# A transformer layer on one Trainium2 core: SBUF start addresses of weights and transposed activations moved by gaps

## The chip, the cores and the metric

The kernel runs on one core of one Trainium2 chip. The metric is device time in microseconds (us), the median of several executions. Before the change it is 925.29 us (three runs, 924.96 to 925.52). Engines in the rows below: PE is TensorE's matmul, PEld its weight load, DVE is VectorE, ACT is ScalarE, POOL is GpSimd.

## The reference

The input is 16 sequences of 512 rows of 256 numbers (fp32). Two blocks follow each other: one with linear attention and an MLP, one with a ternary feed-forward layer. Cut to what matters:

```python
def _linear_attention(x, qkv_w, qkv_b, out_w, out_b):
    qkv = (x @ qkv_w + qkv_b) ...            # 256 -> 768, 16 heads of 16
    qf = elu(q) + 1.0; kf = elu(k) + 1.0
    kv = einsum('bhnd,bhne->bhde', kf, v)
    y_num = einsum('bhnd,bhde->bhne', qf, kv)
    y_den = maximum(einsum('bhnd,bhd->bhn', qf, sum(kf, axis=2)), 1e-6)
    return (y_num / y_den) @ out_w + out_b

def _L0_attn_ref(src, ...):
    x = src + _linear_attention(_layer_norm(src, g1, be1), qkv_w, qkv_b, out_w, out_b)
    h = gelu(_layer_norm(x, g2, be2) @ w1 + b1)          # 256 -> 1024
    return x + h @ w2 + b2                               # 1024 -> 256

def _L0_ffn_ref(x, W1, b1, W2, b2):
    Wq = clip(round(W / (mean(abs(W)) + 1e-5)), -1, 1)   # both weights become -1, 0, 1
    return relu(x @ Wq1.T + b1) @ Wq2.T + b2             # 256 -> 1024 -> 256

x = _layernorm(x + _L0_attn_ref(x, ...))
x = _layernorm(x + _L0_ffn_ref(x, ...))
```

## The kernel before

All large products are made from split operands. An fp32 tile is cut into a high part (`_h`, rounded to the type float32r) and a low part (`_l`, the rest), and a product is summed in PSUM from three passes: high by high, high by low, low by high (`split_product`). Where the weight is ternary (`fq1`, `fq2`) it needs no low part, and two passes do.

A matmul has a stationary operand, 128 columns that are loaded into the array first (the weight load, PEld), and a moving operand of 128 to 512 columns that streams through it. Which tile plays which part differs by stage. In a profile row, `pH<-x1T_h,w_h` names the output, then the moving tile, then the stationary one.

The program has two phases, each a loop over the 16 sequences.

The attention phase (`attention_step`) does per sequence: the k and v projection, 24 matmuls with `wqkv` moving (512 columns) and a slice of `xT` stationary; the q projection, 12 matmuls with `xT` moving and `wqkv` stationary; transposes; the small fp32 products of the attention state; and the output projection of the sequence before, 24 matmuls with `wout` moving (256 columns) and a slice of `yT` stationary (`out_projection`).

The MLP phase (`mlp_step`) does per sequence: the first MLP product, 48 matmuls with `x1T` moving and `w1` stationary (`mlp_up`, line 1043); the second, 32 with `w2_hl` moving over 512 columns and `hT_h` stationary (line 1184) and 32 with 256 columns of `w2_hl` moving and `hT_l` stationary (line 1189); the first ternary product, 32 with `x2T` moving and `fq1` stationary (line 1203); the second, 64 with `fq2` moving over 256 columns and `uT` stationary (line 1223).

The order on every engine is written out by hand, with semaphores between the engines. The change moves no instruction in it. What it moves are places in SBUF. Tiles get their addresses in the order in which `sb(...)` asks for them, one behind the other from byte 16512 of each partition on. Tiles of `whole` stay for the program; the two `ph` stacks are the attention phase and the MLP phase, which share one stretch of memory one after the other. Every tile takes a multiple of 32 bytes. All weights but the small ones stand at the front, in this order: `wqkv`, `wout`, `w1`, `w2_hl`, `fq1`, `fq2`. Each of these is a multiple of 2048 bytes long, so all have the same remainder by 2048.

The declarations put the tiles that TensorE streams at these addresses, given as the remainder by 2048 bytes (a slice within a tile adds multiples of 512, 1024 or 2048 bytes, or 3072 in `wqkv`):

| tiles | before | after |
|---|---|---|
| wqkv, wout, w1, w2_hl, fq1, fq2 | 128 | 0 |
| xT | 672 | 512 |
| yT | 1312 | 1152 |
| x1T, hT | 416 | 0 |
| uT | 416 | 64 |
| x2T | 416 | 1024 |
| ident (moving in transposes) | 256 | 128 |
| xhat | 672 | 256 |
| y_sb | 1312 | 1152 |
| x1 | 416 | 0 |
| x2 | 416 | 64 |

Of the kernel before, what the change touches and what calls it, by code (L numbers as in the profile page):

```python
# [18 lines left out]
P = 128  # L19
# [4 lines left out]
T = N // P  # L24
# [30 lines left out]
def build(nc, src, qkv_w, out_w, w1, w2, fw1, fw2, cols_in, rows_in, const_in, out):  # L55
# [4 lines left out]
    with ExitStack() as whole:  # L60
        def sb(stack, name, shape, dt=F32):
            return stack.enter_context(nc.sbuf_tensor(name, shape, dt))
# [2 lines left out]
            return [whole.enter_context(nc.semaphore(n)) for n in names]  # L65


        wqkv = [sb(whole, f"wqkv_{k}", [P, C, 3 * D], F32R) for k in "hl"]
        wout = [sb(whole, f"wout_{k}", [P, C, D], F32R) for k in "hl"]
        w1s = [sb(whole, f"w1_{k}", [P, C, F], F32R) for k in "hl"]  # L70
# [6 lines left out]
        row_b2 = sb(whole, "row_b2", [P, D])  # L77
        row_fb2 = sb(whole, "row_fb2", [P, D])
        half4 = sb(whole, "half4", [P, T])
        last_bn = sb(whole, "last_bn", [P, T, 6])  # L80
        last_mv = sb(whole, "last_mv", [P, T, 2])
        last_veps = sb(whole, "last_veps", [P, T])
        last_rstd = sb(whole, "last_rstd", [P, T])
        x2_mv = sb(whole, "x2_mv", [P, T, 2])
        x2_veps = sb(whole, "x2_veps", [P, T])
        x2_rstd = sb(whole, "x2_rstd", [P, T])
        minus1 = sb(whole, "minus1", [P, 1])
        warm = sb(whole, "warm", [P, 1])

# [10 lines left out]
        with ExitStack() as ph:  # L100

            qkv_raw = sb(ph, "qkv_raw", [P, C, 3 * D])
            out_raw = sb(ph, "out_raw", [P, C, D])
            w1_raw = sb(ph, "w1_raw", [P, C, F])
            w2_raw = sb(ph, "w2_raw", [P, M, D])

            w_scaled = sb(ph, "w_scaled", [P, C * F])
            below = sb(ph, "below", [P, C * F])
            f1_raw = sb(ph, "f1_raw", [P, C, F])
            f2_raw = sb(ph, "f2_raw", [P, M, D])  # L110
            rows_kv = sb(ph, "rows_kv", [P, 2 * D])
            row_v = sb(ph, "row_v", [P, D])
            be1_wide = sb(ph, "be1_wide", [P, C, P])

            mask = sb(ph, "mask", [P, KW])
            ones = sb(ph, "ones", [P, P])
            row_k1 = sb(ph, "row_k1", [P, D])
            row_out = sb(ph, "row_out", [P, D])
            bv_mask = sb(ph, "bv_mask", [P, C, P])
            bq_neg = sb(ph, "bq_neg", [P, C])  # L120
            bq_one = sb(ph, "bq_one", [P, C])
            abs_sum = sb(ph, "abs_sum", [P, 2, 8])
            abs_tot = sb(ph, "abs_tot", [P, 2])
            thr = sb(ph, "thr", [P, 2])
            thr_neg = sb(ph, "thr_neg", [P, 2])

            src_sb = sb(ph, "src_sb", [P, 2, T, D])
            srcb = sb(ph, "srcb", [P, 2, T, D])
            xhat = sb(ph, "xhat", [P, T, D])
            xT = [sb(ph, f"xT_{k}", [P, C, N], F32R) for k in "hl"]  # L130
            k1 = sb(ph, "k1", [P, T, D])
            ek = sb(ph, "ek", [P, T, D])
            kf = sb(ph, "kf", [P, T, D])
            v_sb = sb(ph, "v_sb", [P, T, C, VW])
            eq = sb(ph, "eq", [P, C, N])
            qf = sb(ph, "qf", [P, C, N])
            kvm = sb(ph, "kvm", [P, C, P])
            kvz = sb(ph, "kvz", [P, C, KW])
            den = sb(ph, "den", [P, 2, 2 * C, HC])
            rden = sb(ph, "rden", [P, 2, 2 * C, HC])  # L140
            y_sb = sb(ph, "y_sb", [P, T, D])
            yT = [sb(ph, f"yT_{k}", [P, C, N], F32R) for k in "hl"]
            x_sb = sb(ph, "x_sb", [P, T, D])

        with ExitStack() as ph:

            x_in = sb(ph, "x_in", [P, T, D])
            r_sb = sb(ph, "r_sb", [P, T, D])
            x1 = sb(ph, "x1", [P, T, D])
            x1T = [sb(ph, f"x1T_{k}", [P, C, N], F32R) for k in "hl"]  # L150

            hT = [sb(ph, f"hT_{k}", [P, M, N], F32R) for k in "hl"]
            z_sb = sb(ph, "z_sb", [P, T, D])

            u_sb = sb(ph, "u_sb", [P, M, N])
            uT = [sb(ph, f"uT_{k}", [P, M, N], F32R) for k in "hl"]
            r2 = sb(ph, "r2", [P, T, D])
            x2 = sb(ph, "x2", [P, T, D])
            x2b = sb(ph, "x2b", [P, T, D])
            x2T = [sb(ph, f"x2T_{k}", [P, C, N], F32R) for k in "hl"]  # L160
            o_sb = sb(ph, "o_sb", [P, T, D])
            last_zs = x1
            last_os = x_in
            last_x2 = r_sb


        pT = whole.enter_context(nc.psum_tensor("pT", [P, C, N], F32))
# [1175 lines left out]
```

## Time and profile before

| | before |
|---|---|
| median of three runs | 925.29 us |
| the profiled execution's own time | 925.21 us |
| its span, first to last instruction | 923.2 us |
| mean granted TensorE clock, share of full speed | 0.999 |
| PE busy | 906.9 us, 98% |
| PEld busy | 791.4 us, 86% |
| DVE busy | 680.0 us, 74% |
| ACT busy | 537.6 us, 58% |
| POOL busy | 262.9 us, 28% |

How to read it: the span of one profiled execution is 923.2 us, and 2.0 us more lie around it. Busy PE time says only that some matmul is in flight. Matmuls are pipelined, so a row's mean ns of one is the time from a matmul's start to its modelled end and is longer than the distance to the next one. The distance is read from the chain of work that ended last, where a piece gives its length in us and the number of its matmuls.

### The profile page before, as it was taken

What the parts mean: (1) busy time and instruction counts of PE and PEld (TensorE: products, weight loads), DVE (VectorE), ACT (ScalarE), POOL (GpSimd) and SP (SyncE); (2) the same over time, 40 slices, a digit from 0 to 9 for tenths busy, and PEclk for the clock granted to TensorE, in tenths of its full rate; (3) what the DMA queues carried; (4) which work ended last, traced back from release to release, by engine and by line L of the source; (5) the groups of instructions that cost most, each with busy time, mean ns of one, the idle gap of its engine ahead of it and who ended that gap; (6) DMA issues with size and microseconds to landing.
All of it is one profiled execution on the core that took longest, in us unless ns stands there. A gap on an engine that the chain in (4) does not pass through costs nothing.

```text
span 923.2 us, 16036 instructions
## 1 busy us (share of the span) xinstructions
PE 906.9 (98%) x5358; PEld 791.4 (86%) x5358; DVE 680.0 (74%) x1699; ACT 537.6 (58%) x961; POOL 262.9 (28%) x253
## 2 busy tenths in 40 slices
PE   6999999999999999999999999999999999999997
PEld 4888988989888888988888888888988889888886
DVE  6878877879897586776857668586775867768576
ACT  4666656565547456483664747557484564836633
POOL 3235221221330314234042331414224042340421
PEclk9999999999999999999999999999999999999999
DMA  8211121121111101101011010110101011010001
GB/s 285 70 73 65 47 83 54 58 79 46 71 67 47 47 23 47 47 23 68 23 45 45 23 68 23 45 40 28 45 34 57 23 45 45 23 68 23 23 23 47
DMA packets 16158, 48.38 MB, mean 52 GB/s; under 512 B 1664, under 2 KB 5120, under 8 KB 16128
## 3 DMA queue, kind: packets, MB, share of 16 engines
q1 hardware_dynamic: 15712, 47.20, 14.3%
q10 hardware_dynamic: 416, 0.80, 0.2%
q8 instruction: 17, 0.28, 0.1%
q14 instruction: 13, 0.11, 0.0%
HBM read 31.21 MB, written 16.78 MB: 52 GB/s over the span
## 4 chain that ended last, share of the span: by engine, by line
PE 95%; DVE 3%; DMA 1%; ACT 0%; issue 0%; POOLq 0%; POOL 0%; ACTq 0%; DVEq 0%
PE pH L1043 35%; PE pO L1184 13%; PE pO L1223 12%; PE pH L1203 12%; PE pO L1189 7%; PE pT L1035 6%; PE pO L1082 3%; PE pO L1043 3%; PE pT L1107 2%; PE pH L1107 2%; DMA qkv_raw<-qkv_w_dram 1%; DVE kf L675 1%; DVE uT_l L962 0%; DVE fq L780 0%; PE pO L1138 0%
## 5 line engine op out<-in xcount | busy, mean ns | idle before, releaser
L255 POOL TENSOR_TENSOR rstd<-veps,half 128x4 f32<-128x4 f32 x62 | 68.3, 1102 | 586.0 <-DVE veps L248 586.0
L881 DVE TENSOR_TENSOR hT_l<-pH,hT_h 128x512 fp32r<-128x512 f32 x128 | 88.4, 691 | 72.1 <-ACT hT_h L566 72.1
L1184 PE MATMUL pO<-w_hl,hT_h 128*128 128x512 f32 x512 | 136.2, 398 | 0.0
L561 ACT ACTIVATE pH<-pH,b1c 128x512 f32<-128x512 f32 x128 | 84.8, 662 | 64.1 <-PE pH L1043 52.5
L1184 PEld LDWEIGHTS pO<-w_hl,hT_h 128*128 128x128 f32 x512 | 91.6, 188 | 16.9
L599 ACT ACTIVATE u_sb<-pH,cols 128x512 f32<-128x512 f32 x128 | 87.4, 686 | 26.9 <-PE pH L1203 23.7
L452 ACT ACTIVATE x<-r,nmr,rstd 128x256 f32<-128x256 f32 x60 | 31.2, 592 | 121.4 <-POOL nmr L257 121.4
L962 DVE TENSOR_TENSOR uT_l<-u_sb,uT_h 128x512 fp32r<-128x512 f32 x128 | 88.5, 692 | 6.0 <-ACT uT_h L603 1.7
L1043 PE MATMUL pH<-x1T_h,w_h 128*128 128x512 f32 x256 | 81.8, 400 | 0.0
L1043 PE MATMUL pH<-x1T_l,w_h 128*128 128x512 f32 x256 | 80.4, 395 | 0.0
L1043 PE MATMUL pH<-x1T_h,w_l 128*128 128x512 f32 x256 | 80.4, 395 | 0.0
L1203 PE MATMUL pH<-x2T_h,fq 128*128 128x512 f32 x256 | 79.9, 395 | 0.3 <-issue 0.3
L1203 PE MATMUL pH<-x2T_l,fq 128*128 128x512 f32 x256 | 80.0, 395 | 0.0
L566 ACT ACTIVATE hT_h<-pH 128x512 fp32r<-128x512 f32 x128 | 76.8, 600 | 3.6
L1189 PEld LDWEIGHTS pO<-w_hl,hT_l 128*128 128x128 f32 x512 | 69.6, 189 | 5.0
L1189 PE MATMUL pO<-w_hl,hT_l 128*128 128x256 f32 x512 | 70.8, 281 | 0.0
L1223 PE MATMUL pO<-fq,uT_h 128*128 128x256 f32 x496 | 70.1, 282 | 0.8 <-DVE uT_h L957 0.6
L1223 PE MATMUL pO<-fq,uT_l 128*128 128x256 f32 x496 | 68.8, 281 | 0.0
L1223 PEld LDWEIGHTS pO<-fq,uT_h 128*128 128x128 f32 x496 | 64.5, 188 | 2.7 <-DVE uT_h L957 1.0
L1223 PEld LDWEIGHTS pO<-fq,uT_l 128*128 128x128 f32 x496 | 62.9, 188 | 0.0
L988 DVE TENSOR_TENSOR z_sb<-pO,x2b 128x512 f32<-128x512 f32 x30 | 20.8, 693 | 56.2 <-PE pO L1223 56.2
L1203 PEld LDWEIGHTS pH<-x2T_h,fq 128*128 128x128 f32 x256 | 47.7, 187 | 12.4 <-issue 0.7
(150 smaller groups left out, 1905.9 us busy)
## 6 DMA issues: line engine op xcount, KB each, us to landing
src_sb<-src_dram SPq DMA_DIRECT2D x16, 512.0 KB, 3.3
x_dram<-x_sb SPq DMA_DIRECT2D x16, 512.0 KB, 2.6
x_in<-x_dram SPq DMA_DIRECT2D x16, 512.0 KB, 3.2
r_sb<-src_dram SPq DMA_DIRECT2D x16, 512.0 KB, 3.3
out_dram<-o_sb SPq DMA_DIRECT2D x15, 512.0 KB, 2.7
w_raw<-w_dram SPq DMA_DIRECT2D x2, 1024.0 KB, 8.8
f_raw<-fw_dram SPq DMA_DIRECT2D x2, 1024.0 KB, 8.5
qkv_raw<-qkv_w_dram ACTq DMA_DIRECT2D x1, 768.0 KB, 6.2
```

Of the source, the lines that this page charges most:

```text
L255: nc.gpsimd.tensor_tensor(rstd[n][:], veps[n][:], half4[:], ALU.pow).then_inc(scale_done[n], 1)
L561: nc.scalar.activation(pH[:, m % 4], pH[:, m % 4], ACT.Gelu, bias=b1c[:, m:m + 1]).then_inc(g_done, 1)
L566: nc.scalar.activation(hT[0][:, m], pH[:, m % 4], ACT.Copy).then_inc(hh_done, 1)
L599: nc.scalar.activation(u_sb[:, m], pH[:, m % 4], ACT.Relu, bias=cols[:, COL_FB1 + m:COL_FB1 + m + 1]).then_inc(u_done, 1)
L881: nc.vector.tensor_tensor(hT[1][:, m], pH[:, m % 4], hT[0][:, m].bitcast(F32), ALU.subtract).then_inc(hl_done, 1)
L962: nc.vector.tensor_tensor(uT[1][:, m], u_sb[:, m], uT[0][:, m].bitcast(F32), ALU.subtract).then_inc(ul_done, 1)
L1035: mm = nc.tensor.transpose(pT[:, c, t * P:(t + 1) * P], src_tile[:, t, c * P:(c + 1) * P], ident[:])
L1043: mm = nc.tensor.matmul(out_ap, lhs(a, w, c), rhs(a, w, c), start=n == 0 and c == 0, stop=n == 2 and c == chunks - 1)
L1184: return nc.tensor.matmul(pO[:, t % 2], hT[0][:, m, t * P:(t + 1) * P], w2_hl[:, m], start=m == 0, stop=m == M - 1)
L1189: nc.tensor.matmul(pO[:, t % 2, 0:D], hT[1][:, m, t * P:(t + 1) * P], w2_hl[:, m, 0:D], start=False, stop=False)
L1203: mm = nc.tensor.matmul(pH[:, m % 4], fq1[:, c, m * P:(m + 1) * P], x2T[a][:, c], start=a == 0 and c == 0, stop=a == 1 and c == C - 1)
L1223: return nc.tensor.matmul(bank, uT[a][:, m, t * P:(t + 1) * P], fq2[:, m], start=a == 0 and m == 0, stop=a == 1 and m == M - 1)
```

## The change

The change adds four tiles that nothing reads or writes, as gaps: 1920 bytes ahead of the weights, 256 bytes ahead of `xT`, 64 bytes ahead of `uT`, 960 bytes ahead of `x2T`. Seven small tiles of the last sequence (288 bytes) move from `whole` to the end of the MLP phase's stack, so that what stands behind them moves forward by 288 bytes. No instruction is added, removed or moved on any engine, and none changes its shape, its waits or its counts; only the addresses in the instructions differ. In both layouts each tile starts on a multiple of 32 bytes. In the layout before, every pair of streamed tile and weight differs by 32 in the remainder by 64; after, all of them are multiples of 64.

```diff
+        def gap(stack, name, size):
+            sb(stack, name, [P, size // 4])
+
+        gap(whole, "gap_weights", 1920)
         wqkv = [sb(whole, f"wqkv_{k}", [P, C, 3 * D], F32R) for k in "hl"]
...
-        last_bn = sb(whole, "last_bn", [P, T, 6])
-        last_mv = sb(whole, "last_mv", [P, T, 2])
-        last_veps = sb(whole, "last_veps", [P, T])
-        last_rstd = sb(whole, "last_rstd", [P, T])
-        x2_mv = sb(whole, "x2_mv", [P, T, 2])
-        x2_veps = sb(whole, "x2_veps", [P, T])
-        x2_rstd = sb(whole, "x2_rstd", [P, T])
...
             xhat = sb(ph, "xhat", [P, T, D])
+            gap(ph, "gap_xT", 256)
             xT = [sb(ph, f"xT_{k}", [P, C, N], F32R) for k in "hl"]
...
             u_sb = sb(ph, "u_sb", [P, M, N])
+            gap(ph, "gap_uT", 64)
             uT = [sb(ph, f"uT_{k}", [P, M, N], F32R) for k in "hl"]
...
             x2b = sb(ph, "x2b", [P, T, D])
+            gap(ph, "gap_x2T", 960)
             x2T = [sb(ph, f"x2T_{k}", [P, C, N], F32R) for k in "hl"]
             o_sb = sb(ph, "o_sb", [P, T, D])
...
+            last_bn = sb(ph, "last_bn", [P, T, 6])
+            last_mv = sb(ph, "last_mv", [P, T, 2])
+            last_veps = sb(ph, "last_veps", [P, T])
+            last_rstd = sb(ph, "last_rstd", [P, T])
+            x2_mv = sb(ph, "x2_mv", [P, T, 2])
+            x2_veps = sb(ph, "x2_veps", [P, T])
+            x2_rstd = sb(ph, "x2_rstd", [P, T])
```

## Rows read from the trace of the kernel before

**Rows 1.** The page: busy time by engine, and the TensorE clock.
```profile
PE 906.9 (98%) x5358; PEld 791.4 (86%) x5358; DVE 680.0 (74%) x1699; ACT 537.6 (58%) x961; POOL 262.9 (28%) x253
PEclk9999999999999999999999999999999999999999
```

**Rows 2.** The page: shares of the chain that ended last, by engine, by line.
```profile
PE 95%; DVE 3%; DMA 1%; ACT 0%; issue 0%; POOLq 0%; POOL 0%; ACTq 0%; DVEq 0%
PE pH L1043 35%; PE pO L1184 13%; PE pO L1223 12%; PE pH L1203 12%; PE pO L1189 7%; PE pT L1035 6%; PE pO L1082 3%; PE pO L1043 3%; PE pT L1107 2%; PE pH L1107 2%; DMA qkv_raw<-qkv_w_dram 1%; DVE kf L675 1%; DVE uT_l L962 0%; DVE fq L780 0%; PE pO L1138 0%
```

**Rows 3.** Waits of PE: who for whom, us in total, times, longest.
```profile
PE pO L1117 <- DMA qkv_raw<-qkv_w_dram: 7.6, 1, 7.6
PE pO L1082 <- DVE kf L675: 2.3, 2, 1.7
```

**Rows 4.** The chain, one MLP step: start us, length us, matmuls.
```profile
470.36 8.40 PE pH L1043 x36
478.76 0.88 PE pT L1035 x8
479.63 2.79 PE pH L1043 x12
482.43 7.47 PE pH L1203 x32
...
490.13 0.94 PE pO L1189 x8
491.07 1.87 PE pO L1184 x8
...
502.02 7.58 PE pO L1223 x64
```

**Rows 5.** The chain, one attention step, same columns.
```profile
200.34 5.59 PE pH L1043 x24
...
206.80 2.79 PE pH L1043 x12
...
212.48 1.43 PE pO L1043 x12
213.91 1.44 PE pH L1043 x12
```

**Rows 6.** Groups by line and form: shape xcount, busy us, mean ns, idle before.
```profile
L1184 PE MATMUL pO<-w_hl,hT_h 128*128 128x512 f32 x512 | 136.2, 398 | 0.0
L1184 PEld LDWEIGHTS pO<-w_hl,hT_h 128*128 128x128 f32 x512 | 91.6, 188 | 16.9
...
L1043 PE MATMUL pH<-x1T_h,w_h 128*128 128x512 f32 x256 | 81.8, 400 | 0.0
...
L1203 PE MATMUL pH<-x2T_l,fq 128*128 128x512 f32 x256 | 80.0, 395 | 0.0
...
L1189 PE MATMUL pO<-w_hl,hT_l 128*128 128x256 f32 x512 | 70.8, 281 | 0.0
L1223 PE MATMUL pO<-fq,uT_h 128*128 128x256 f32 x496 | 70.1, 282 | 0.8 <-DVE uT_h L957 0.6
...
L1043 PE MATMUL pH<-wqkv_h,xT_h 128*128 128x512 f32 x128 | 41.5, 406 | 0.1
...
L1043 PE MATMUL pH<-xT_h,wqkv_h 128*128 128x512 f32 x64 | 21.3, 413 | 0.0
...
L1043 PE MATMUL pO<-wout_h,yT_h 128*128 128x256 f32 x68 | 14.8, 299 | 0.0
...
L1043 PE MATMUL pH<-wout_h,yT_h 128*128 128x256 f32 x60 | 12.1, 281 | 0.0
```

**Rows 7.** Busy time by stretch: an MLP step, then two attention steps.
```profile
470.36:509.60 39.24, 39.24 (x226) 34.03 (x225) 27.72 (x68) 23.47 (x40) 11.98 (x10) 1.00 0.11 40
...
200.34:216.98 16.64, 16.64 (x111) 14.97 (x110) 13.08 (x39) 8.78 (x17) 3.51 (x7) 1.00 0.18 64
217.00:233.60 16.60, 16.60 (x111) 14.93 (x109) 15.22 (x40) 9.50 (x20) 4.09 (x7) 1.00 0.18 64
```

## The prediction

> **What bounds the kernel now.** Read the page's busy times first: PE is busy 906.9 of 923.2 us, VectorE 74%, at a granted clock in the top tenth throughout [rows 1]. Busy alone doesn't say that PE is the bound, so the chain that ended last comes next: 95% of it is PE, and its largest lines are the float32r products (1043, 1184, 1223, 1203, 1189) [rows 2]. Then the waits: PE waits 7.6 us for the first weight and 2.3 us for `kf` [rows 3]. PE is never kept waiting inside a loop, so the time of the kernel is the sum of the distances between matmul starts. A change of addresses can only act through these distances, or on engines that have slack.
>
> The distances follow from the chain's pieces, length by count. With 512 columns moving: 8.40 / 36 = 233.3 ns (`x1T` over `w1`), 7.47 / 32 = 233.4 (`x2T` over `fq1`), 1.87 / 8 = 234 (`w2_hl` over `hT_h`) [rows 4]; 5.59 / 24 = 232.9 (`wqkv` over `xT`), 2.79 / 12 = 232.5 (`xT` over `wqkv`) [rows 5]. With 256 columns moving: 7.58 / 64 = 118.4 (`fq2` over `uT`), 0.94 / 8 = 117.5 (`w2_hl` over `hT_l`) [rows 4]; 2.87 / 24 = 119.6 (`wout` over `yT`) [rows 5].
>
> At the granted 2.4 GHz, one column per cycle, 512 columns are 213.3 ns and 256 are 106.7. So each matmul takes 20.0 ns or 11.7 to 12.9 ns more than its columns. Nothing waits there; this excess is all that an address could take away.
>
> **The change part by part.** The four gaps and the move of the small tiles add no instruction, no DMA and no wait: cost 0 as such. The small tiles are used once, behind the last sequence, by VectorE and GpSimd instructions of the same shape. DMA, ScalarE, VectorE and GpSimd operands also get other addresses. If one of these engines took a few per cent longer, PE would hide it: in an MLP step of 39.24 us VectorE is busy 27.72 and ScalarE 23.47; in an attention step of 16.6 us VectorE is busy 13.08 to 15.22 [rows 7]. A VectorE 5% slower still fits under both (15.22 x 1.05 = 16.0). Without that cover 5% of its 680.0 us would be 34 us, but the cover is there.
>
> What is left is the distance between float32r matmuls. Their number [rows 6]: with 512 columns, 512 on line 1184, 3 passes x 256 with `x1T`, 2 x 256 on 1203, 3 x 128 with `wqkv` moving, 3 x 64 with `xT` moving: 512 + 768 + 512 + 384 + 192 = 2,368. With 256 columns, 512 on line 1189, 1,024 on 1223 (two passes of 496, and 32 more that write another bank at the end), 3 x (68 + 60) = 384 with `wout`: 1,920. Together 4,288, and at the distances above 2,368 x 233.3 + 1,536 x 118.4 + 384 x 119.6 = 552.5 + 181.9 + 45.9 = 780 us of the span.
>
> Can an address matter at all? The rows hold one sign for it and one against. For: `wout` over `yT` and `fq2` over `uT` have the same shapes and the same weight offset, 128; they differ in the stationary tile's start, 1312 against 416, and take 119.6 against 118.4 ns [rows 4, 5]. That is 1.14 ns per matmul by the unrounded quotients, though another phase with other neighbours. Against: with 512 columns the streamed tile stands at 416 or 672, the weight is the moving or the stationary one, and five pairs take 232.5 to 234 ns, equal within the rounding of short pieces. But these pairs have one thing in common: the two operands always differ by 32 in the remainder by 64. After the change no pair does. So the trace has sampled one class of relation, and the change goes to another, of which it says nothing direct.
>
> Bounds from both sides. Below: all the excess goes, 2,368 x 20.0 + 1,536 x 11.7 + 384 x 12.9 = 47.4 + 18.0 + 5.0 = -70 us. Above: slices add multiples of 512 bytes, so after the change every pair but `fq2`/`uT` (64 apart) and `wout`/`yT` (1152 apart) starts on one remainder by 512; if these get their excess twice, it is 2,368 x 20.0 + 512 x 11.7 = +53 us. The nearest row to either is the 1.14 ns between two pairs of one shape. Applied to all 4,288 matmuls it is 4,288 x 1.14 = 4.9 us.
>
> Of its sign I take minus. The excess is there in every pair that was sampled, and ten times the one difference that offsets are seen to make; room below is certain, since the columns alone set a floor 8% lower, and room above isn't shown by any row. This is a weak sign, and the chances below say so.
>
> Sum against the profiled execution: 925.21 - 4.9 = 920.3 us; the median of the runs stands 0.08 us above it, so 920.4 us, 0.53% less.
>
> A place where the Trainium skill speaks against the change: the rows show weight loads of 188 ns beside matmuls [rows 6] and an excess that goes with the columns moved, about 20 ns for 512 and 12 for 256, though each has a load of the same 128 columns. TensorE: Matmul & The Clock Gate, Part 2 (step 1), says that the moving operand and the weight load have independent SBUF read ports, so that a load takes no bandwidth from the running matmul. By that rule the relation between the two addresses is worth 0 and the time stays at 925.3. The excess by columns rather than by load agrees with it.
>
> The same page's section on the back-to-back issue gap gives N / 2.4 + 2.5 ns, 215.8 and 109.2 ns for these widths; the rows show 233.3 and 118.4, so by measurement it doesn't hold for float32r at the offsets of before. If the change brought it about, the sum would be an estimated -59 us by the page.
>
> **The rivals.** *Nothing moves.* Offsets don't reach the stream: for it, the five equal pairs at 512 columns [rows 4, 5] and an excess that follows the columns; against it, the 1.14 ns of `wout`, and that only one class of relation was sampled. Time 925.3.
>
> *A large part of the excess goes.* If the 32-byte shift between the streams is what costs the 20 ns, clean alignment gives back up to 70 us, 855. VectorE sets no earlier limit in the MLP phase (39.24 - 112 x 0.020 - 96 x 0.0117 = 35.9 us against 27.72) and just about one in attention (16.6 - 36 x 0.020 - 24 x 0.0129 = 15.6 against 15.22) [rows 7]. Half of it gives 890. Against: wide and narrow streams, streams from either side and weights on either side show the same excess, which looks like a property of float32r streaming rather than of a chance relation.
>
> *The streams collide.* The other side: tiles on equal remainders put the moving and the stationary read on the same lines of the memory at the same moments, where 32 bytes of shift kept them apart. It acts on all products but `fq2` over `uT` and `wout` over `yT`, which stay off by 64 and 128 bytes from a multiple of 512. At about the size of the one difference seen it costs up to +4.9 us: 930.2; at the bound +53: 979. It decides as soon as the distance of `L1043 x36` in an MLP step rises over 8.44 us. For it: the change makes equal remainders in the most costly lines. Against: a stream of 2,048 bytes passes over every remainder within one matmul, whatever its start, so a start that is equal need not stay so.
>
> **How the numbers follow.** The forecast, a step of the order of the one seen, faster by 0.2 to 1.1%: 0.42. A large part of the excess goes, under 915 us: 0.14. Nothing moves, within 0.2%: 0.24. Collision, slower by over 0.2%: 0.20. About 0.2% (1.9 us) is what a measurement of this kernel can tell from no change. Hence faster 0.56, same 0.24, slower 0.20. The time is that of the likeliest case, 920.4 us. Since cases of both signs hold much of the chance, its own range is 915 to 923.5; the range over all cases reaches down into the large release as far as a third of the excess (925.3 - 25 = 900) and up past the near collision, 900 to 931, leaving out about 0.08 below and 0.07 above.
>
> **What would show each step.** If the forecast holds, the chain of the changed kernel has the same pieces with the same counts; `L1203 x32` falls from 7.47 toward 7.43 us, `L1223 x64` from 7.58 toward 7.51, `wout`'s 24 from 2.87 toward 2.84, transposes (0.88 for 8) stay. If nothing moves, all pieces agree within 0.01 us. If the excess goes, `L1043 x36` falls to 8.2 us or less. A collision shows in `L1043 x36`, `L1184` and `L1203` and not in `L1223`. The prediction is wrong in kind if PE's distances stay equal and the time moves all the same, through VectorE, ScalarE or DMA waits that the chain doesn't hold now.

## The result and the profile after

The changed kernel takes 914.32 us (median of four runs, 914.17 to 916.12) against 925.35 us before. The ratio is 0.9886, with a 95% interval of 0.9869 to 0.9903: 1.1% faster, 11.0 us.

Its page, the busy times and the clock, answers to [rows 1]:

```profile
PE 897.2 (98%) x5358; PEld 793.0 (87%) x5358; DVE 681.0 (75%) x1699; ACT 537.2 (59%) x961; POOL 263.3 (29%) x253
PEclk9999999999999999999999999999999999999999
```

The counts are the same, VectorE, ScalarE and GpSimd are busy for as long as before within 1 us, and PE alone has lost 9.7 us. This execution has a span of 914.1 us, the longest of the four; the other three have 912.1 to 912.3. Its trace accounts for that: from 277.4 to 280.9 us the granted clock is at half, 1.2 GHz, while PE is busy throughout, which is 1.75 us of lost work. Shortly before, PE had waited 1.9 us for VectorE's `kf`. The trace of before has a wait of 1.7 us at the same place and keeps the full clock there, and so does a run below with a wait of 2.0 us (everything 32 bytes farther). So about 1.8 us of the span belong to this execution and not to the layout.

The chain that ended last, one MLP step of the changed kernel: start us, length us, matmuls. It answers to [rows 4]; the line numbers are 7 higher.

```profile
467.64 8.19 PE pH L1050 x36
475.83 0.87 PE pT L1042 x8
476.71 2.75 PE pH L1050 x12
479.46 7.25 PE pH L1210 x32
...
486.94 0.95 PE pO L1196 x8
487.89 1.84 PE pO L1191 x8
...
498.76 7.54 PE pO L1230 x64
```

One attention step of it, one earlier in the order than that of [rows 5], same columns:

```profile
182.49 5.49 PE pH L1050 x24
...
188.85 2.74 PE pH L1050 x12
...
194.25 1.43 PE pO L1050 x12
195.68 1.42 PE pH L1050 x12
```

Busy time by stretch of the same two steps: length, then busy us (count) of PE, PEld, DVE, ACT and POOL, granted clock, DMA share, GB/s. The MLP step is that of [rows 7]; the attention step is again one earlier, where PE's 16.46 us stood at 16.64 before.

```profile
467.64:506.30 38.66, 38.66 (x226) 34.06 (x225) 27.78 (x68) 23.45 (x40) 11.95 (x10) 1.00 0.12 41
182.49:198.95 16.46, 16.46 (x109) 14.94 (x109) 13.06 (x36) 11.27 (x27) 4.04 (x7) 1.00 0.18 64
```

Length by count gives the distances:

| moving over stationary | columns | before, ns | after, ns | matmuls | difference, us |
|---|---|---|---|---|---|
| x1T over w1 (8.40 + 2.79, now 8.19 + 2.75 for 48) | 512 | 233.1 | 227.9 | 768 | -4.0 |
| x2T over fq1 (7.47, now 7.25 for 32) | 512 | 233.4 | 226.6 | 512 | -3.5 |
| w2_hl over hT_h (1.87, now 1.84 for 8) | 512 | 234 | 230 | 512 | -2 |
| wqkv over xT (5.59, now 5.49 for 24) | 512 | 232.9 | 228.8 | 384 | -1.6 |
| xT over wqkv (2.79, now 2.74 for 12) | 512 | 232.5 | 228.3 | 192 | -0.8 |
| fq2 over uT (7.58, now 7.54 for 64) | 256 | 118.4 | 117.8 | 1,024 | -0.6 |
| w2_hl over hT_l (0.94 or 0.95, now 0.95 for 8) | 256 | 118 | 119 | 512 | 0 to +0.4 |
| wout over yT (2.87, now 2.85 for 24) | 256 | 119.6 | 118.8 | 384 | -0.3 |

The sum is -12.4 to -12.8 us against a measured -11.0. The pieces are rounded to 0.01 us, which on the pieces of 8 matmuls alone is 0.6 us in a row of 512, so the rows say where the gain lies better than how large each part is. The whole of it is in the distance between matmuls, and nearly the whole of that where 512 columns move.

What the steps don't show is how evenly it comes. The matmuls of the changed kernel by order of time, at the start of an MLP step (start us, length, engine, line, operands):

```profile
467.48 0.63 PE L1050 MATMUL pH<-x1T_h,w_h 128*128 128x512 f32 x2
467.95 0.62 PE L1050 MATMUL pH<-x1T_h,w_l 128*128 128x512 f32 x2
468.41 0.62 PE L1050 MATMUL pH<-x1T_l,w_h 128*128 128x512 f32 x2
468.87 0.62 PE L1050 MATMUL pH<-x1T_h,w_h 128*128 128x512 f32 x2
469.32 0.62 PE L1050 MATMUL pH<-x1T_h,w_l 128*128 128x512 f32 x2
469.77 0.61 PE L1050 MATMUL pH<-x1T_l,w_h 128*128 128x512 f32 x2
...
472.04 0.62 PE L1050 MATMUL pH<-x1T_h,w_l 128*128 128x512 f32 x2
```

From start to start of a pair it is 0.47, 0.46, 0.46, then 0.45 us. The stream needs some six matmuls after another product to reach its pace, and then holds it at (472.04 - 469.32) / 12 = 226.7 ns. In the layout before, the same stream never comes to it: its pairs start 0.46 to 0.47 us apart to the end of the 36. So the product with 48 matmuls in two pieces averages 227.9 ns, the one whose predecessor is of the same kind 226.6, and `w2_hl` over `hT_h`, which is broken up every 8 matmuls by one of 256 columns, only 230.

### The profile page after: what moved, and what is told of

Read it like the earlier page. It is cut to its first block, busy times and chain, and to the rows that moved or that the text cites. A ratio compares the mean times of both kernels' runs of the same rounds, so it can differ in the third digit from the quotient of the medians.

```text
span 914.1 us, 16036 instructions
## 1 busy us (share of the span) xinstructions
PE 897.2 (98%) x5358; PEld 793.0 (87%) x5358; DVE 681.0 (75%) x1699; ACT 537.2 (59%) x961; POOL 263.3 (29%) x253
## 4 chain that ended last, share of the span: by engine, by line
PE 95%; DVE 3%; DMA 1%; ACT 1%; issue 0%; POOLq 0%; POOL 0%; ACTq 0%; DVEq 0%
PE pH L1050 34%; PE pO L1191 13%; PE pO L1230 13%; PE pH L1210 12%; PE pO L1196 7%; PE pT L1042 6%; PE pO L1089 3%; PE pO L1050 3%; PE pT L1114 2%; PE pH L1114 2%; DVE kf L682 1%; DMA qkv_raw<-qkv_w_dram 1%; DVE uT_l L969 0%; PE pO L1130 0%; DVE fq L787 0%
```

## The experiments

Theory 1 was that the relation between the two addresses by 64 decides: before, moving and stationary tile always differ by 32. Theory 2: the weights' place on multiples of 2048. Theory 3: each tile's own start on a multiple of 64. Theory 4: among multiples of 64 the finer relation counts as well.

**Everything moved by 1920, relations kept.**

```diff
--- the kernel before
+        gap(whole, "gap_weights", 1920)
         wqkv = [...]
```

> The kernel before with 1920 bytes put ahead of the weights and nothing else: weights on multiples of 2048, every tile behind them moved by the same 1920, so the distance between moving and stationary tile is that of before in every pair. Theory 1 (the relation of the two addresses by 64 decides, absolute places don't): 925.3 us, distances 233.3 ns (512 columns) and 118.4 ns (256). Theory 2 (the absolute place of the weights decides): 914 us, 227 and 117.8 ns. Theory 3 (what decides is whether a tile starts on a multiple of 64, for its own sake): the weights did before and still do, activations did not and still do not: 925.3 us.

Measured 925.46 us, ratio 0.9996 (0.998 to 1.0013). The chain of its MLP step:

```profile
431.51 8.40 PE pH L1047 x36
...
443.57 7.47 PE pH L1207 x32
```

These are the figures of before to the digit. Weights on multiples of 2048 do nothing by themselves; theory 2 falls.

**32 bytes ahead of the activations of the kernel before.**

```diff
--- the kernel before
+            gap(ph, "gap_ph0", 32)
             qkv_raw = ...
...
+            gap(ph, "gap_ph1", 32)
             x_in = ...
```

> The kernel before with 32 bytes put ahead of each phase's tiles: activations at 448 (x1T, hT, uT, x2T), 704 (xT), 1344 (yT), weights still at 128. Every pair now differs by a multiple of 64, none by a multiple of 512. Theory 1 (the relation by 64): at or near the changed kernel, 914 to 917 us, x1T over w1 at 227 ns. Theory 2 (weights on 2048): 925.3 us. Theory 4 (the pair's relation by 512 or 2048 must be near 0): no or half a gain, 920 to 926 us.

Measured 919.07 us, ratio 0.9928 (0.9903 to 0.9953). One gap of 32 bytes in each phase brings 6.3 us, over half of the gain, with no weight and no streamed activation on a multiple of 256. The chain of its MLP step:

```profile
429.41 8.40 PE pH L1048 x36
...
438.69 2.76 PE pH L1048 x12
441.45 7.33 PE pH L1208 x32
...
451.79 0.91 PE pO L1194 x8
...
460.76 7.54 PE pO L1228 x64
```

The line that theory 1 gave 227 ns, `x1T` over `w1`, is at 233.3 in its 36 and 230 in its 12; `x2T` over `fq1`, at the same relation of 320, is at 229. And 8 matmuls of 256 columns take 0.91 us, 113.8 ns each, less than anywhere in the changed kernel. A multiple of 64 is needed, then, but doesn't say enough.

**32 bytes ahead of the activations of the changed kernel.** The edit is the same two gaps.

> The changed kernel with 32 bytes put ahead of each phase's tiles, so that all activations are 32 farther from the weights: 544, 32, 96, 1056 against 0. Theory 1 (the relation by 64): the gain is gone, 925 us, x1T over w1 at 233.3 ns. Theory 2 (weights on 2048): 914.3 us. Theory 4 (near 0 by 512): little is lost, 915 to 918 us.

Measured 925.76 us, ratio 1.0 (0.999 to 1.001). Its MLP step:

```profile
431.56 8.41 PE pH L1052 x36
...
443.63 7.47 PE pH L1212 x32
```

All of the gain is gone with 32 bytes. Theory 4 in the form "near to 0 is good" falls.

**Everything, weights too, 32 bytes farther.**

```diff
--- the changed kernel
-        gap(whole, "gap_weights", 1920)
+        gap(whole, "gap_weights", 1952)
```

> The changed kernel with the first gap 1952 instead of 1920 bytes: every tile, weights included, stands 32 bytes farther, so no large tile starts on a multiple of 64, and the relation in each pair is that of the changed kernel. Theory 1 (relation alone): 914.3 us, x1T over w1 at 227 ns after the first matmuls, x2T over fq1 at 227. Theory 3 (each tile's own start on a multiple of 64): 925 us or more, 233 ns.

Measured 914.98 us, ratio 0.989 (0.9874 to 0.9907), as the changed kernel. Its MLP step:

```profile
427.40 8.19 PE pH L1050 x36
...
439.21 7.25 PE pH L1210 x32
```

No large tile of this kernel starts on a multiple of 64, and nothing is lost; theory 3 falls. Against the run before it, every activation stands at the same place, and the weights (with the small tiles of `whole`) have moved, from 0 to 32: it is the difference that counts.

**Other tiles meet, at the addresses of before.**

```diff
--- the kernel before
-  split_product(pH[:, m % 4], lambda a, w, c: w1s[w][:, c, m * P:(m + 1) * P], ...x1T...)
+  split_product(pH[:, m % 4], lambda a, w, c: x1T[w][:, c, m % 4 * P:(m % 4 + 1) * P], ...x1T...)
...
-  matmul(pH[:, m % 4], fq1[:, c, m * P:(m + 1) * P], x2T[a][:, c], ...)
+  matmul(pH[:, m % 4], fq1[:, c, m * P:(m + 1) * P], w1s[a][:, c, 0:N], ...)
```

> The kernel before with no address changed. Two products take other operands from tiles that are there: the first MLP product has its stationary slices from x1T instead of w1 (416 over 416), the first ternary one its moving stream from w1 instead of x2T (128 over 128); what these two compute is left out. If the relation between the stream's and the load's address is what decides, both lines fall from 233.3 to 227 ns without any gap in memory, while the other lines stay at 233. If it is a relation to something else (the PSUM bank, the writes of the other engines, the place of the weights as such), both stay at 233.3 ns.

One run, 918.16 us. The chain:

```profile
499.80 7.57 PE pO L1223 x64
507.37 8.18 PE pH L1043 x36
519.16 7.29 PE pH L1203 x32
```

Both lines fell, to 227.2 and 227.8 ns, and `fq2` over `uT`, which was left alone, stays at 118.3. No gap in memory was made and the writes of the other engines go where they went. By itself this run leaves a rival, since each product also reads other data than before, in one case both operands from one tile. With the two runs before it, which read the same data and move only one side against the other, it shows that what decides is the relation within the pair that TensorE reads, the moving stream and the weights loaded beside it.

**Without the three inner gaps.** The changed kernel without `gap_xT`, `gap_uT`, `gap_x2T`: `xT` at 256, `yT` 896, `uT` and `x2T` at 0.

> The changed kernel without the gaps ahead of xT, uT and x2T: weights, x1T, hT, uT and x2T all at 0, xT at 256, yT at 896. Theory 1 (relation by 64 alone): 914.3 us, no difference in any line. Theory 4 (each pair's finer relation matters too): x2T over fq1 or fq2 over uT get slower by 1 to 6 ns a matmul, 1 to 4 us in all, 915 to 918 us, while x1T over w1 and w2_hl over hT stay as in the changed kernel.

Measured 918.01 us (916.6 to 921.12), ratio 0.9917 (0.9885 to 0.995). Its MLP step keeps 8.19, 2.74 and 7.25 us, and one line differs:

```profile
460.51 7.67 PE pO L1227 x64
```

`fq2` over `uT` is at 119.8 ns at a relation of 0, against 117.8 at 64: 1,024 x 2.0 = 2.1 us, which is what the gap of 64 bytes buys. The gaps of `xT` (256 or 512) and `x2T` (0 or 1024) buy nothing that shows. The medians are 3.7 us apart, but they mix executions with and without the stretch at half clock. The two profiled ones both have it; the changed kernel's row stands first, this run's second (columns as above):

```profile
277.40:280.90 3.50, 3.50 (x19) 3.50 (x19) 3.01 (x8) 2.07 (x4) 0.00 (x0) 0.51 0.00 0
277.40:280.90 3.50, 3.50 (x19) 3.50 (x18) 3.01 (x8) 1.99 (x4) 0.00 (x0) 0.51 0.00 0
```

Their spans are 914.1 and 916.0 us, 1.9 apart, and the executions at a mean clock of 0.999 have 912.3 and 914.5, 2.2 apart. So the price of the missing gap is the 2.1 us of `fq2` over `uT`. One of this run's four executions, 921.12 us, stays unexplained.

**Three other sets of offsets,** weights at 0, in the changed kernel.

> The changed kernel with other multiples of 64, weights at 0 as there: xT 128, yT 1216, x1T 128, hT_h 256, hT_l 64, uT 192, x2T 64. Theory 1 in its bare form (only the remainder by 64 matters): all lines as in the changed kernel, 914.3 us. Theory 4 (among multiples of 64 the relation matters too, and for 512 columns multiples of 256 are the good ones, as the two runs with weights at 0 and at 128 suggest): x1T and x2T lines at 229 to 233 ns, w2_hl over hT_h at 227 to 230, the lines of 256 columns between 114.6 and 120; 916 to 920 us.

> The same with xT 384, yT 1088, x1T 256, hT_h 128, hT_l 320, uT 128, x2T 128. Bare theory 1: 914.3 us. Theory 4: x1T over w1 at 227 ns as at 0, w2_hl over hT_h and x2T over fq1 at 229 to 233, and w2_hl over hT_l at 114.6 ns as where it last stood 320 from its weight; 914 to 919 us.

> The same with xT 0, yT 832, x1T 0, hT_h 1024, hT_l 1472, uT 448, x2T 704. Bare theory 1: 914.3 us. Theory 4: x1T over w1, xT over wqkv and w2_hl over hT_h as in the changed kernel (227 to 230 ns), x2T over fq1 at 229 or more, the lines of 256 columns between 114.6 and 120; 913 to 918 us.

Measured 920.7, 919.79 and 918.15 us, ratios 0.9948 (0.9932 to 0.9964), 0.9941 (0.9921 to 0.9961) and 0.9923 (0.9903 to 0.9943). The bare form of theory 1 falls. The profiled executions of the first two have a stretch at half clock and that of the third hasn't, so the totals compare to about 2 us only; the pieces below lie where the clock is 1.00. From the second of them:

```profile
431.21 8.18 PE pH L1054 x36
...
443.01 7.46 PE pH L1214 x32
```

Here `x1T` at 256 runs at 227.2 ns and `x2T` at 128 at 233.1. In the first, `x1T` at 128 has 8.37 us for 36, 232.5 ns, and `x2T` at 64 has 7.34 for 32, 229.4. In the third, `x2T` at 704 has 7.46, 233.1, and `x1T` at 0 has 8.23, 228.6. With 512 columns, the offsets 0, 256 and 1024 gave the low pace, 64 and 320 a middle one or, once, none, and 128 and 704 none. For `xT`, 0, 256 and 512 are low (5.49 us for 24) and 128 and 384 are not (5.59 or 5.60).

**Shorter weight loads.**

```diff
--- the kernel before, and the same in the changed one
-  split_product(pH[:, m % 4], lambda a, w, c: w1s[w][:, c, m * P:(m + 1) * P], ...)
+  split_product(pH[0:64, m % 4], lambda a, w, c: w1s[w][:, c, m * P:m * P + 64], ...)
...
-  matmul(pH[:, m % 4], fq1[:, c, m * P:(m + 1) * P], ...)
+  matmul(pH[0:32, m % 4], fq1[:, c, m * P:m * P + 32], ...)
```

> The kernel before, at its own addresses, with fewer stationary columns in two products: x1T over w1 takes 64 columns instead of 128 and writes 64 partitions of its bank, x2T over fq1 takes 32 and writes 32 (the rest of those outputs is left out). The moving side, 512 columns, stays. If the excess of 20 ns comes from the weight load that runs beside the stream, it falls with the load's length: about 223 ns for 64 columns, 218 for 32. If it belongs to the float32r stream itself, both lines stay at 233.3 ns.

> The same two products cut in the same way in the changed kernel. Load beside stream: the 13.3 ns that are left at 128 columns fall to about 220 ns in all for 64 and 216 to 217 for 32. Stream itself: 227 ns in both lines.

One run each, 923.2 and 919.6 us. From the first, groups by form and the chain:

```profile
L1043 PEld LDWEIGHTS pH<-x1T_l,w_h 128*64 128x64 f32 x256 | 34.5, 135 | 24.5
L1203 PEld LDWEIGHTS pH<-x2T_l,fq 128*32 128x32 f32 x256 | 27.6, 108 | 31.8
...
508.93 8.32 PE pH L1043 x36
520.89 7.45 PE pH L1203 x32
```

And from the second, in the layout after the change:

```profile
507.53 8.28 PE pH L1050 x36
519.43 7.41 PE pH L1210 x32
```

The loads are shorter (135 and 108 ns against 188) and the distances hardly fall: 231.1 and 232.8 ns before, where 128 columns give 233.3 and 233.4. In the changed layout they rise, to 230.0 and 231.6, from 227.5 and 226.6. Both theories missed. The excess isn't a toll in proportion to the load beside the stream, and it isn't the stream's own either, since the load's length moves it up and down. In a good relation the full load of 128 columns gives the best pace that was seen.

**The best of each, put together,** in two versions.

> A version put together from the best place seen for each pair, weights at 0: xT 512, yT 1088, x1T 256, hT_h 256, hT_l 320, uT 1344 (64 by 256), x2T 1024. If each line keeps the distance that it had where it was seen: wout 117.2 (from 118.65), w2_hl over hT_l 114.6 to 116.1 (from 118.95), the rest as in the changed kernel: 384 x 1.4 + 512 x 3 to 4 ns, 2 to 2.6 us less than the changed kernel, 912 us. If the distances depend on the phase that the line before leaves: 912 to 916 us.

> As the last, but x1T and hT_h stay at 0 as in the changed kernel, hT_l 320, uT 320, x2T 1024, xT 512, yT 1088. Same sum: 912 us where each line keeps what it had, w2_hl over hT_l at 114.6 to 116.1 ns and fq2 over uT at 117.6; 912 to 916 us where the phase of the line before matters.

Measured 913.62 us, ratio 0.9877 (0.9859 to 0.9894), and 914.83 us, ratio 0.9883 (0.9865 to 0.9901). Neither can be told from the changed kernel. In the first, `w2_hl` over `hT_l`, 320 from its weight as where it had run at 113.8 ns:

```profile
447.56 1.84 PE pO L1195 x8
449.40 0.94 PE pO L1200 x8
...
458.40 7.54 PE pO L1234 x64
```

It takes 0.94 us for 8, 117.5 ns. What it had in one layout it didn't keep in another, in which the product before it (`hT_h`) stands elsewhere. A third layout, the second set of offsets above, had the same 320 with `hT_h` at 128: 0.92 to 0.94 us for 8. And 0.91 us came once more at another relation, 64, in the first set, in one piece of four in each step. So the pair's own relation doesn't fix the pace of this product; that the product before it does is not shown, since several tiles moved at once.

**A wider spacing of the moving tiles,** at two offsets of `uT`: the changed kernel's 64, and 320 in a layout in which `x1T`, `hT` and `yT` stand elsewhere too.

```diff
-  matmul(bank, uT[a][:, m, t * P:(t + 1) * P], fq2[:, m], ...)
+  matmul(bank, uT[a][:, m, t * P:(t + 1) * P], w2_hl[:, m, 0:D], ...)
```

> The changed kernel with the second ternary product streaming the first 256 columns of w2_hl's rows (each 2048 bytes behind the last) instead of fq2 (1024 bytes each, one behind the other); its sums are left out. If 256 columns reach their floor of 113.3 ns, which is half of the 226.7 of 512 columns, only where a tile begins on the same remainder by 2048 each time, line 1230 falls from 117.8 to 113 to 115 ns. If the spacing of the moving tiles is nothing, it stays at 117.6 to 117.8.

> The same exchange in a layout with uT at 320 (and x1T and hT_h at 256, hT_l at 320, yT at 1088). In the kernel before with 32 bytes put in, w2_hl over hT_l ran at 113 to 114 ns once settled, 320 apart. If spacing and relation together make the floor, line 1230 is at 113 to 114 ns here and not in the last run; if neither matters, 117.6.

One run each, 914.2 and 915.15 us; the product takes 7.54 us for 64 in both, 117.8 ns as in the changed kernel. The spacing made no difference.

## Why the prediction was wrong

The direction, the place and the wide range (900 to 931 us) held; the size did not. 4.9 us were forecast and 11.0 measured, and 914.3 us lies just under the forecast's own range of 915 to 923.5. The direction was in part luck: it rested on what the text itself called a weak sign, and the runs have layouts that gain nothing (32 bytes more) and a product that an address made slower (`uT` at 0).

**The bound held.** PE's chain is the time; every other engine did the same work in the same time, DMAs too, and the cover for VectorE was not needed. The sentence that PE never waits inside a loop was a little too strong: the 2.3 us of [rows 3] are two waits for `kf` within the attention phase, 0.6 us before the matmul at 92.6 us and 1.7 before that at 278.1. After the change they are 0.7 and 1.9 us, so the bound stands.

**The count of what could move held.** The excess over the columns, 70 us in the sum, is what the change drew on, and it took a sixth of it.

**The step that failed is the price.** The prediction took 1.14 ns per matmul, from `wout` over `yT` against `fq2` over `uT`, as the nearest row, and laid it on all 4,288 matmuls alike. That row is a difference between two 256-column products within the one class of relation that the layout before holds. The change goes to another class, and there the 512-column products fell by 4 to 6.8 ns each, about 11.9 us over 2,368 matmuls where the sum had 2.7. The 256-column products, for which the row was measured, went between 0.8 ns down and about 1 ns up, together 0.5 to 0.9 us down over 1,920 where the sum had 2.2. The text had said itself that of the new class the trace says nothing direct; the price then had no row, and the two ends of the bound, -70 and +53, were all there was. The case "a large part of the excess goes, under 915 us", at 0.14, is where the result fell, though with a sixth of the excess and not the half with which it was priced; Its sign came true to the hundredth, `L1043 x36` at 8.2 us or less (8.19), and its condition, the 32-byte shift, is the mechanism that the runs confirm. The forecast's step had no mechanism of its own, only the size of the one difference in view.

**The observation that carried the right answer** was the one sentence on what all pairs had in common, 32 in the remainder by 64. It was the condition of the rival of the large release, and that rival was talked down because equal excess everywhere "looks like a property of float32r streaming rather than of a chance relation". The run with 32 bytes shows that this alone is worth 6.3 us, and the changed kernel with 32 bytes more shows that all 11 hang on it.

**The five equal pairs, taken as a sign against an effect,** were the weak reading. Five relations that share one property are one sample of that property. The rival "nothing moves" got 0.24 for it.

**The collision rival** expected cost where remainders by 512 are equal. For `fq2` over `uT` it is so by 2.0 ns (119.8 at 0, 117.8 at 64), and 0 is even 1.4 ns worse than the layout before (118.4); for 512 columns an equal remainder is the best place. Its sign to look for, `L1043 x36` above 8.44 us, did not appear: 8.19.

**The Trainium skill's rule of independent read ports** (TensorE: Matmul & The Clock Gate, Part 2, step 1) would have left the time at 925.3. Here it doesn't hold for the time: with the same activations' places, weights at 0 or at 32 make 925.8 or 915.0 us, and other pairs of tiles at unchanged addresses fell from 233.3 to 227 ns. The measurement decides. By what path the two reads affect each other is not shown. That the excess didn't fall in proportion to the load's length speaks against a mere share of bandwidth.

**The Trainium skill's 215.8 ns** for 512 columns (TensorE: Matmul & The Clock Gate, Back-to-back issue gap, there the gap of isolated matmuls) was not reached in any layout. The settled pace of the good ones is 226.6 to 226.7 ns, and 256 columns came in pieces of two layouts to 113.8, about half of it. By the runs here 13.3 ns above 512 columns' own 213.3 look like a floor for float32r; that nothing gets under it was not shown.

What stays open: by what mechanism the relation acts; why a stream of 256 columns reaches the lower pace in one place and not in another with the same relation; why multiples of 256 serve the wide streams and 0 is the worst of the multiples of 64 tried for `uT`, which ran at 117.8 at 64. A theory that gives all these numbers was not found.

## What to carry to other kernels

Where TensorE is the bound and waits for nothing, divide the length of a run of matmuls by their count and compare it with columns over the granted clock; an excess of several per cent that all pairs share is worth one run in which all activations are shifted by 32 bytes against the weights. Set the start of the tile that moves and the tile that is loaded to a difference that is a multiple of 64. For streams of 512 columns take a multiple of 256, since other multiples of 64 gave here from nothing to about 60% of what a multiple of 256 gave; for streams of 256 columns a difference of 0 was worse than 64 in the one product where both were tried. Then check each product's pace, since a good offset in one place didn't always hold in another layout. Before two layouts are compared by a few us, see whether one execution has a stretch at half clock that the other hasn't. When all samples of a trace share a property, its rows give no price for leaving it.

## What the runs showed of the hardware

- Float32r matmuls of 128 stationary columns with 512 moving run at 232.5 to 234 ns where the two tiles' starts differ by 32 modulo 64 and settle at 226.7 ns where they differ by a multiple of 256 (0, 256, 512 and 1024 were tried), at a granted clock of 1.00 in both.
- Absolute addresses didn't matter: 1920 bytes more everywhere changed 925.4 us to 925.5, and 32 bytes more everywhere left the changed kernel at 915.0, within its runs.
- The pace depends on more than the pair. After a product of another kind it takes some six matmuls to settle, and a product of 8 matmuls took 113.8 or 117.5 ns each with its own pair's relation the same (320); what made that difference is not shown.
- A shorter weight load is not a cheaper one for the stream: with 32 stationary columns the distance was 232.8 ns in the layout before and 231.6 in the one after, against 233.4 and 226.6 with 128.
- A stretch of 3.5 us at half clock, 1.2 GHz, is in some executions and not in others of about the same program: the changed kernel's profiled one had it from 277.4 us on, after a wait of PE of 1.9 us, and was 1.8 us longer than the other three; the run with everything 32 bytes farther had a wait of 2.0 us there and kept the clock.
